# Last half layer of a four-layer model on eight cores: mask products split around the queries, attention in two halves of 8 heads

### Which function is being tuned?

```python
weights = (x @ router_w)[..., 0] + router_b[0]
k = int(CAP * s)                      # 64 of s = 512
topv, topi = jax.lax.top_k(weights, k)
sel_mask = (weights > topv[:, -1][:, None])
kc = k - 1                            # 63
sel_idx = jnp.sort(topi[:, :kc], axis=1)
x_sel, pos_sel, w_sel = x[bidx, sel_idx], position_ids[bidx, sel_idx], weights[bidx, sel_idx]
m_sel = m[bidx[:, :, None], sel_idx[:, :, None], sel_idx[:, None, :]]
hn = rmsnorm(x_sel, ln1)
q, kk, v = rope(heads(hn @ wq), pos_sel), rope(heads(hn @ wk), pos_sel), heads(hn @ wv)
a = softmax(q kk^T / sqrt(hd) + m_sel)
x1 = x_sel + (a v) @ wo
x2 = x1 + gelu(rmsnorm(x1, ln2) @ w1) @ w2
out = zeros.at[bidx, sel_idx].set(x2 * w_sel[..., None])
return out + x * (1.0 - sel_mask)[..., None]
...
x = x + gb * ffn(h, ...)              # h = layernorm(x) * (1 + cb) + sb
```

### What was edited?

TensorE gets five products of a constant matrix with 512 constant columns, whose result nobody reads, in the pause between the router product and the gather. The mask products of the first two column groups stay ahead of the turn of the normed rows and the projection to queries, keys and values, those of the last two go behind them. ScalarE takes root and sine ahead of the two copies. Scores are scaled, masked, reduced and exponentiated in two halves of 8 heads, with a wait for each half. The counts that tell which tokens pass unchanged (`keep`) move from behind `slots` to behind the softmax sums. The kept rows are gated and added to `X` right after the second norm; at the end only the processed rows are gated and added.

```diff
@@ -243,6 +243,12 @@
     ins.then_inc(L.hT_made, 1)
+def pe_fill(nc, m, bank, count, columns=512):
+    for _ in range(count):
+        nc.tensor.matmul(bank[:, 0:columns], m.ones[:, :], m.count_up[:, 0:columns], start=True, stop=True)
...
@@ -2106,6 +2112,7 @@
                 nc.tensor.matmul(bank[0][:, :], router_wide[:, :], m.hT[:, :], start=True, stop=True).then_inc(weights_made, 1)
+                pe_fill(nc, m, bank[6], 5)
                 pe.wait_ge(slots_ready, 1)
...
@@ -2113,11 +2120,19 @@
                 pe.wait_ge(mask_loaded, 16)
-                for c in range(NT):
+                def mask_rows(c):
                     for j in range(NT):
...
                                                start=(j == 0), stop=(j == NT - 1))
-                ins.then_inc(rows_masked, 1)
+                    return ins
+                mask_rows(0)
+                mask_rows(1)
+                turn_xr(1, bank[5])
+                nc.tensor.matmul(bank[0][0:KC, 0:3 * P], xT[:, :], w['L3_qkv'][:, :], start=True, stop=True).then_inc(qkv_made, 1)
+                mask_rows(2)
+                mask_rows(3).then_inc(rows_masked, 1)
                 for j in range(NT):
...
@@ -2125,8 +2140,6 @@
                 ins.then_inc(mask_made, 1)
-                turn_xr(1, bank[5])
-                nc.tensor.matmul(bank[0][0:KC, 0:3 * P], xT[:, :], w['L3_qkv'][:, :], start=True, stop=True).then_inc(qkv_made, 1)
                 pe.wait_ge(rotated_ready, 1)
...
@@ -2139,16 +2152,16 @@
                     ins.then_inc(scores_made, 1)
-                pe.wait_ge(exps_ready, 1)
                 pe.wait_ge(slotsT_ready, 1)
...
                 for g in range(2):
+                    pe.wait_ge(exps_ready, g + 1)
                     for h in range(HH):
...
                     ins.then_inc(exps_turned, 1)
-                pe.wait_ge(expsT_ready, 2)
-                then()
                 for h in range(H):
+                    if h % HH == 0:
+                        pe.wait_ge(expsT_ready, h // HH + 1)
                     ins = nc.tensor.matmul(bank[5][0:KC, h * HD:(h + 1) * HD], expsT[:, h, :], qkv[:, 2 * P + h * HD:2 * P + (h + 1) * HD],
...
@@ -2174,16 +2187,18 @@
                 act_copy_hT(act, nc, m, L, bank[7])
+                act.wait_ge(ms_ready, 1)
+                nc.scalar.activation(ms[:, :], ms[:, :], ACT.Sqrt).then_inc(ms_root, 1)
+                act.wait_ge(angle_ready, 1)
+                nc.scalar.activation(angle[:, :, :], angle[:, :, :], ACT.Sin).then_inc(sines_ready, 1)
                 act.wait_ge(rows_masked, 1)
...
                 nc.scalar.activation(slotsT[:, :], bank[4][0:KC, :], ACT.Copy).then_inc(slotsT_ready, 1)
-                act.wait_ge(ms_ready, 1)
-                nc.scalar.activation(ms[:, :], ms[:, :], ACT.Sqrt).then_inc(ms_root, 1)
-                act.wait_ge(angle_ready, 1)
-                nc.scalar.activation(angle[:, :, :], angle[:, :, :], ACT.Sin).then_inc(sines_ready, 1)
-                act.wait_ge(scores_ready, 1)
-                nc.scalar.activation(exps[:, :, :], exps[:, :, :], ACT.Exp).then_inc(exps_ready, 1)
+                for g in range(2):
+                    act.wait_ge(scores_ready, g + 1)
+                    half = exps[:, g * HH:(g + 1) * HH, :]
+                    nc.scalar.activation(half, half, ACT.Exp).then_inc(exps_ready, 1)
                 for g in range(2):
...
@@ -2239,10 +2254,6 @@
-                for j in range(NT):
-                    count_tokens(j, 2, ALU.is_ge, ones_wide[:, :], reach)
-                    dve.drain()
-                nc.vector.tensor_scalar(keep[:, :], reach[:, :], K - 0.5, None, ALU.is_ge)
                 dve.wait_ge(gathered, 1)
...
@@ -2298,21 +2309,27 @@
                 for g in range(2):
+                    part = slice(g * HH, (g + 1) * HH)
                     dve.wait_ge(scores_made, g + 1)
-                    nc.vector.scalar_tensor_tensor(out=exps[:, g * HH:(g + 1) * HH, :],
+                    nc.vector.scalar_tensor_tensor(out=exps[:, part, :],
                                                    in0=bank[1 + g][0:KC, 0:HH * KC].rearrange("p (h k) -> p h k", h=HH),
...
                                                    op0=ALU.mult, op1=ALU.add)
-                dve.drain()
-                nc.vector.reduce_max(top[:, :], exps[:, :, :], axis=AX.X)
-                dve.drain()
-                nc.vector.tensor_tensor(exps[:, :, :], exps[:, :, :], bc(top[:, :].unsqueeze(2), [KC, H, KC]), ALU.subtract)\
-                    .then_inc(scores_ready, 1)
-                dve.wait_ge(exps_ready, 1)
-                nc.vector.reduce_sum(sums[:, :], exps[:, :, :], axis=AX.X)
+                    dve.drain()
+                    nc.vector.reduce_max(top[:, part], exps[:, part, :], axis=AX.X)
+                    dve.drain()
+                    nc.vector.tensor_tensor(exps[:, part, :], exps[:, part, :], bc(top[:, part].unsqueeze(2), [KC, HH, KC]), ALU.subtract)\
+                        .then_inc(scores_ready, 1)
+                for g in range(2):
+                    dve.wait_ge(exps_ready, g + 1)
+                    nc.vector.reduce_sum(sums[:, g * HH:(g + 1) * HH], exps[:, g * HH:(g + 1) * HH, :], axis=AX.X)
                 dve.drain()
...
                 dve.drain()
+                for j in range(NT):
+                    count_tokens(j, 2, ALU.is_ge, ones_wide[:, :], reach)
+                    dve.drain()
+                nc.vector.tensor_scalar(keep[:, :], reach[:, :], K - 0.5, None, ALU.is_ge)
                 dve.wait_ge(pv_made, 1)
...
@@ -2322,15 +2339,22 @@
                 normed(2, x_sel[:, :], bank[7], col('ln2'))
+                gate = mod_row(m, L.layer, 3 * L.half + 2)
+                nc.vector.tensor_tensor(m.h[:, :, :], m.h[:, :, :], gate, ALU.mult)
+                dve.drain()
+                for j in range(NT):
+                    nc.vector.scalar_tensor_tensor(out=m.X[:, j, :], in0=m.h[:, j, :], scalar=keep[:, j:j + 1], in1=m.X[:, j, :],
+                                                   op0=ALU.mult, op1=ALU.add)
                 dve.wait_ge(down_made, 1)
...
                 dve.wait_ge(out_made, 1)
-                for j in range(NT):
-                    nc.vector.scalar_tensor_tensor(out=y[:, j, :], in0=m.h[:, j, :], scalar=keep[:, j:j + 1], in1=bank[3][:, j * P:(j + 1) * P],
-                                                   op0=ALU.mult, op1=ALU.add)
-                dve_add_gated(dve, nc, m, L, y[:, :, :])
+                nc.vector.tensor_tensor(y[:, :, :], bank[3][:, :].rearrange("p (j c) -> p j c", c=P), gate, ALU.mult)
+                dve.drain()
+                nc.vector.tensor_tensor(m.X[:, :, :], m.X[:, :, :], y[:, :, :], ALU.add)
+                dve.drain()
...
```

### What did one profiled run look like?

The page is one execution under the profiler, slowest core; times in us unless marked ns, Lnnn a source line. Parts: engine busy times, 40 slices in busy tenths (PEclk is TensorE's granted clock), DMA queues, the critical chain, the costliest instruction groups (busy, mean ns, idle before and its releaser), DMA issues. The chain is left out here.

```text
span 1058.4 us, 10303 instructions; the slowest of 8 cores (1054.4 to 1058.4 us)
## 1 busy us (share of the span) xinstructions
PE 634.5 (60%) x2824; PEld 341.4 (32%) x2824; DVE 710.2 (67%) x1943; ACT 490.4 (46%) x1180; POOL 242.2 (23%) x228
## 2 busy tenths in 40 slices
PE   4599488559337987888888885759872000000264
PEld 1467332128213221333333333437661000000154
DVE  4711544350587664999999974695555899999653
ACT  3344157313232557677777741434331666666012
POOL 0000000020000003777777741150000522210100
PEclk9799759769655898899999998779885555555555
DMA  9400500000000000000000000000000000000100
GB/s 265 111 1 1 156 4 1 0 1 1 1 17 13 1 1 1 1 0 1 1 1 0 1 1 1 0 0 1 1 1 1 1 1 0 1 1 0 40 1 10
DMA packets 10225, 16.89 MB, mean 16 GB/s; under 512 B 1836, under 2 KB 4408, under 8 KB 10040
## 3 DMA queue, kind: packets, MB, share of 16 engines
q1 hardware_dynamic: 10168, 16.24, 5.4%
HBM read 15.19 MB, written 0.26 MB: 15 GB/s over the span
## 5 line engine op out<-in xcount | busy, mean ns | idle before, releaser
L1401 POOL TENSOR_TENSOR L_W<-l2a_in_row,l2a_uT 128x512 f32<-128x512 f32 x128 | 164.7, 1289 | 187.1 <-ACT l2a_in_row L1365 182.2
L1585 DVE TENSOR_TENSOR_SCAN L_W<-psum,L_W 128x1024 f32<-128x1024 f32 x64 | 145.9, 2279 | 1.9 <-POOL L_W L1401 1.9
L1940 ACT ACTIVATE l3a_ring<-l3a_pre 128x32 f32<-128x32 f32 x512 | 106.1, 233 | 49.8 <-DVE l3a_pre L1989 49.8
L1989 DVE TENSOR_TENSOR_SCAN l3a_pre<-psum,l3a_ring 128x64 f32<-128x64 f32 x512 | 120.7, 277 | 5.1 <-POOL l3a_ring L1950 0.8
L1263 PE MATMUL psum<-l2a_products,ident 128*128 128x512 f32 x256 | 122.0, 600 | 0.0
L1365 ACT ACTIVATE l2a_in_row<-psum 128x512 f32<-128x512 f32 x128 | 76.5, 597 | 61.3 <-PE psum L1197 61.0
L1197 PE MATMUL psum<-l2a_grouped,l2a_three_hot 96*128 96x512 bf16 x256 | 79.8, 394 | 39.2 <-DVE l2a_products L1594 35.8
L1926 PE MATMUL psum<-turned,l3a_xr 128*128 128x128 f32 x8 | 2.1, 441 | 158.1 <-DVE l3a_xr L2001 158.1
L1373 ACT ACTIVATE psum<-l2a_deltaT,side_by_side 128x511 f32<-128x511 f32 x128 | 88.0, 687 | 0.2
L1594 DVE TENSOR_TENSOR l2a_products<-L_W,psum 128x1024 f32<-128x1024 f32 x64 | 76.3, 1192 | 1.2 <-issue 0.8
L1263 PEld LDWEIGHTS psum<-l2a_products,ident 128*128 128x128 f32 x256 | 49.2, 193 | 40.7 <-issue 32.1
(11 more groups left out here) (539 smaller groups left out, 1273.7 us busy)
## 6 DMA issues: line engine op xcount, KB each, us to landing
side_by_side<-in_side_by_side_dram SPq DMA_DIRECT2D x1, 2321.0 KB
L_W<-in_L_ffn_W_dram SPq DMA_DIRECT2D x1, 2048.0 KB
L_W<-in_L_ffn_wi_dram SPq DMA_DIRECT2D x1, 2048.0 KB, 11.3
l0a_wmod<-in_L_wmod_dram SPq DMA_DIRECT2D x4, 384.0 KB, 10.4
l3b_mask<-_ffn_attention_mask_dram SPq DMA_DIRECT2D x1, 1024.0 KB, 6.4
l2a_grouped<-l2a_parts SPq DMA_DIRECT2D x12, 64.0 KB, 2.0
turned<-in_turned_dram SPq DMA_DIRECT2D x1, 512.0 KB, 8.4
X<-in_L_attn_x_dram SPq DMA_DIRECT2D x1, 256.0 KB, 6.0
```

Of the source, the lines that this page charges most:

```text
L1401: nc.gpsimd.tensor_tensor(inputs[:, n % OUTS, :], in_row[:, n % ROWS_IN, :], uT[:, :], ALU.mult).then_inc(input_ready, 1)
L1585: nc.vector.tensor_tensor_scan(state[p % 3].rearrange(both), decay[:, rows, :].rearrange(both), inputs[:, rows, :].rearrange(both), 0.0, A ...
L1940: nc.scalar.activation(ring[:, (t + 1) % RING, own, 0], pre[:, own, 1], ACT.Tanh).then_inc(step_done[c], 1)
L1989: nc.vector.tensor_tensor_scan(pre[:, own, :].rearrange(flat), decay[:, own, :].rearrange(flat), ring[:, t % RING, own, :].rearrange(flat) ...
```

### What were the times without the change?

| | |
|---|---|
| time, median of 3 runs | 1060.97 us (1060.44 to 1061.06) |
| the profiled execution, its own time | 1060.14 us |
| span of its slowest core (3) | 1058.4 us |
| spans of the 8 cores | 1054.4 to 1058.4 us |
| mean granted clock of the 8 cores | 0.766 to 0.772 |
| last half layer on core 3 | about 985.7 to 1055.4 us |

### Did it help?

Change in run time: -0.6%.

The changed kernel takes 1053.72 us (median of 20 runs, lowest 1051.77), the kernel before 1061.38 us (median of 20, lowest 1059.73). The ratio is 0.994, with a 95% interval of 0.9915 to 0.9965.

What follows compares the result with a forecast made beforehand. The prediction took the last half layer as one chain through TensorE, VectorE and ScalarE, mostly at clock 0.5. Savings of 3.5 + 3.1 + 1.2 = 7.8, plus about 1 for the clock, gave 8.8 us: 1052.2 us, range 1049.5 to 1055.0.

Steps and rivals of the forecast that it cites:

- Mask products: Query path of the last half layer: half the products moved beside angles and rotation, queries ready near 1023.3 instead of 1026.85, 3.5 us saved.
- Clock: TensorE's gap before the gather: constant products raise the clock, speeding gather and some mask products, 1 to 2.5 us, about 1 counted.
- Attention: Softmax in halves of 8 heads: queries ready to attention product in 11.2 us instead of 14.3, 3.1 us saved.
- this cap: Attention: four counts of kept rows (3.3 us) end about when the product with the values (3.55) does, limiting the gain.
- End: Tail of the half layer: four combinations (1.12 us) leave, gating hides under 4.4 us of up, gelu and down; 1.2 us saved.
- The way to a slower kernel: Whole kernel: clock low, 1.2 us overshoot, counts on the path (3.3 us), halves costing nearly as much (about 4): 1062 us, chance 0.02.

### Why was the prediction right on the mask products and the end, too high on attention and in part wrong on the clock?

The main cause of the 8.1 us is the order in which TensorE takes its work around the query path. With the mask products split around the projection, root and sine taken ahead of ScalarE's copies, and nothing else changed, the kernel took 1057.9 us against 1061.0, and the half layer was 3.55 us shorter. The other terms add up beside it: softmax in halves 2.4 to 2.6 us, less work at the end 1.2 us, a faster gather 0.8 us. The sum is 3.55 + 2.6 + 1.2 + 0.8 = 8.2 us, the measured shortening of the half layer (68.60 to 60.42 us).

Mask products. The prediction carried the chain forward at the low clock and got queries ready 3.5 us earlier. Without the constant products the first score product stands at 36.41 us instead of 39.96: 3.55 us. The time came from idle time of TensorE. In the kernel before it waited 3.33 us for the rotation, all mask products long done; with half of them moved into that wait it no longer waits there, and has become what limits the stretch: the rotation, ready at 1018.66 us, is turned at 1020.91. The prediction had this right. But the sentence that introduced it, that VectorE waits 7.13 us for a root which ScalarE computes only behind the mask products, named the wait and not its price. With the root alone moved ahead the wait fell to 0.27 us and the half layer gained 0.4 us, because TensorE still turned the rows behind all mask products. The time of these products goes with their weights: 16 matrix instructions with 128 columns of weights and 63 moving columns take 3.67 us, 32 with 63 columns of weights and the same 63 moving ones take 3.68 us, 32 with 63 columns of weights and only 8 moving ones take 3.58 us, and weight loads fill 3.48 or 3.49 us of each. The Trainium skill, TensorE: Matmul & The Clock Gate, LDWEIGHTS (loading the stationary operand), says that the load time goes by the columns of the weights; the trace agrees in proportion. An estimate by its figure, columns divided by 1.2 ns, is 107 ns for 128 columns; the trace has 3.48 us / 16 = 218 ns of load time for each, at the granted clock 0.50, and the measurement decides.

Clock. The prediction expected the constant products to end by 1007 us and the gather and a part of the mask products to run faster, for 1 to 2.5 us, and counted about 1 us. The constant products raised the granted clock from 0.50 (1.2 GHz) to 1.00 (2.4 GHz) while they ran without a break (without them it stayed at 0.50), ended 3.2 us ahead of the gather, and the gather took 1.11 instead of 1.97 us. The part about the mask products failed: the clock was back at 0.50 before the first of them, and their first half took 3.67 us, their second 3.68. Without the constant products the half layer was 0.8 us longer, the kernel 1.2 us. So the gather alone gave about what was counted, and the upper part of the range had nothing to come from. Nor is the gain there on every core: from slots to the end of the gather it took 1.70 to 2.00 us on four cores instead of 2.77, but on one core of the kernel with the counts put back the clock fell just before the gather, and it took 2.76. The Trainium skill, TensorE: Matmul & The Clock Gate, What's actually happening, has the throttled clock as the default and activity as what releases it; the constant products agree, but the mask products kept TensorE busy for 7.08 us without a break in the kernel before, and the clock stayed at 0.50.

Attention, the step that missed. The prediction had 11.2 us from queries ready to the attention product (VectorE's operation behind the product with the values), 3.1 us saved. Measured were 11.81 us, 2.6 us saved. Of the missing 0.6 us, 0.36 lie ahead of the product with the values: 11.2 us less its 3.55 leaves 7.65, and it began after 8.01. The first half of the scores reached VectorE after 2.01 us, 0.2 more than half of the score products' 3.68; the other 0.2 us are spread over the operations on the halves (0.67 to 0.68 us each, the exponential 0.62) and were not taken apart. The product itself took 3.58 us. The last 0.2 us are the counts: VectorE was through with them and free for the attention product 0.2 us after the product with the values had ended. The prediction had named this cap, but the counts reached past the product only because of a pause of 0.44 us in front of them, of which the prediction had nothing. With the counts put back to the front a pause of 0.42 us stood ahead of the first maximum and attention took 11.98 us, so the move of the counts gained 0.17 us, by where the pause fell and not by the plan.

End. The prediction took 1.12 us and its gap out of the end and hid the early gating beside the products: 1.2 us. Measured 2.65 to 1.46 us, and with the old end put back the stretch from the up product to the last product stayed at 7.24 us and the kernel took 1054.8 us.

The sum of 8.8 us was too high by 0.6 to 0.7 us, against a measured 8.2 us in the half layer and 8.1 us in the kernel; the attention term accounts for 0.5 of it, the clock term for 0.2. The time, 1053.7 us as the median of all runs and 1053.0 us undisturbed, lies in the range of 1049.5 to 1055.0, up to 1.5 us above the point of 1052.2. The way to a slower kernel that the prediction named did not come about in any of its parts: the clock rose and the constant products did not overshoot, the counts cost 0.2 us and not 3.3, and a halved operation cost 0.67 us against 1.20.

### What carries over to other kernels?

A long wait in the profile names what came last, not what the path would gain: before counting it, look for the next thing that the same step needs, here TensorE, whose own queue held the work 7 us further. What moving work can gain is the idle time of the engine that it moves on (3.33 us here); once that is filled, the engine itself is the limit. In this chain at the low clock, a sum carried forward operation by operation, with every engine's order kept, was good to 0.1 us at the mask products and the end, and 0.6 us short where a block was cut into halves; leave half a microsecond for hand-overs and small pauses there. Work that can move costs nothing only in the shadow of a longer step on another engine, and it is worth comparing the two lengths: 1.8 us of gating beside 4.4 us was free, 3.3 us of counts beside 3.6 us was not quite.

### What did the runs show of the hardware that was not expected?

VectorE has a pause of 0.42 to 0.46 us without a visible cause, once in the last half layer and on all eight cores, in every kernel here with the softmax in halves. With the counts behind the softmax it stands in front of the counts, with the counts in front of the gather (or in the kernel before with halves) in front of the first maximum; that it goes by the place in the engine's sequence of instructions is a guess. In the timelines of the kernel before and of those with only the split or only the root moved no such idle stands in that half layer. What makes it was not tried.

The raised clock did not last to the work that could have used it. On core 7 it was still 1.00 from 1004 to 1007 us, in which TensorE worked 0.58 us; it fell between 1008 and 1009 us, with TensorE busy again, and was at 0.50 when the mask products began at 1009.59. These did not raise it: from 1010 to 1013 us they kept TensorE busy for all 3.00 us at 0.50, and in the kernel before for 7.08 us, while the constant products, busy without a break as well behind the router product, had raised it within their 6.21 us. What tells the two apart was not tried. Where the fall comes decides what the constant products are worth: on core 7 it came near the end of the gather of the rows (1.11 us), on core 3 of the kernel with the counts put back just ahead of it (1.97 us, as without them).
